# Three-product F32R for two experts, rows on one partition and a new order of work in a two-layer decoder kernel

## The chip, the cores and the metric

One Trainium2 chip, all 8 cores. Each core runs the same program on its own 4 of the 32 sequences, without talking to the others. The time is device microseconds of the slowest core, for one execution of the whole computation. In one core, TensorE (PE) multiplies matrices into PSUM, VectorE (DVE) and ScalarE (ACT) do elementwise work and read PSUM, GpSimd (POOL) does elementwise work in SBUF, and SyncE (SP) issues transfers. They run side by side and wait for one another on semaphores. Line numbers (L559) are those of the kernel before.

## The reference

Two decoder layers on x [32, 64, 128], six sublayers, each followed by a layer normalization:

```python
x = ln(x + linear_attention(x))                      # A: elu+1 features, 16 heads of 8
x = ln(x + causal_cross_attention(x, context))       # B: biases, scale 1/sqrt(8)
x = ln(x + moe(x))    # C: 2 shared experts (mean) + 4 routed, softmax gate, top 2;
                      #    expert = relu(x W1 + b1) W2 + b2, hidden 512
x = ln(x + rope_self_attention(x))                   # D: q, k with bias, rotary, causal
x = ln(x + relative_bias_attention(context, x))      # E: key mask, bias by distance
y = gelu(x W1 + b1) W2 + b2                          # F: one expert of 8 ...
x = ln(x + y * softmax(x Wr)[7])                     #    ... weighted by its router probability
```

Everything is float32. All six experts of C are computed for all tokens and weighted afterwards.

## The kernel before

A core holds 256 tokens as two tiles of 128 (T = 2); "tile 0" and "tile 1" go through each sublayer one behind the other. Activations are kept token by row (`x_new`) and, for products, transposed (`xT`); TensorE transposes by a product with the identity (`turn_x`), ScalarE copies the result (`take_xT`). The order of work is written by hand: each engine has its own program, and semaphores tie them. Nothing loops over data; each line of a program is issued once or a few times.

**Start (A).** SyncE issues the transfers in the order of use. `row` holds the bias rows; it is declared on 128 partitions, zeroed by GpSimd (L1245), and only then is partition 0 loaded (L275). TensorE runs seven fillers (`keep_busy`, products of zeros of 512 bf16 columns into an unused bank), opens the k and v sums with the bias rows (L314, L316), adds the k (L321) and v (L324) products, then q (L328), which waits for all of the second part of `pa`. VectorE copies v (`v_ones`, L877), then forms phi_k; the state products (L337) need both.

**Attention (B, D, E)** runs by `attention_body` on each engine: scores, row maximum, shift, exponential, transposes of the probabilities (L432), products with the values (L459, `attend`), division (`divide_heads`), transpose of the heads, output projection (L470). Fillers stand in TensorE's program in between. A normalization is statistics (`collect`), `variance`, a reciprocal root (`deviation`, on ScalarE by logarithm and exponential or on GpSimd by a power), `normalize`.

**Experts (C).** 24 blocks of 128 hidden columns. The first four run per tile (`hidden_half`, L550), the rest with both tiles at once (`hidden`, L559, 256 columns). ScalarE adds the bias and applies relu (`activate`, L792) into a ring of six buffers (`h`, which lies in `shifted`), and `output` (L575) adds the block's second product to the expert's bank, three blocks behind. The first products rotate over three banks (`h_bank`). VectorE works out the gate in ten steps (`gate_step`), adds up biases and experts in `y_C` (`add_sum_C`), and normalizes. The last three blocks' outputs run tile 0, then tile 1.

**C to D.** `open_rotated` puts the bias of q, k and their turned copies into four banks (L400), `project_rotated` adds the products (L383), VectorE multiplies by cos and sin (`rope_products`) and adds (`rope_sum`), ScalarE and GpSimd mask the keys.

**Layer F.** `first_tile` for tile 0, then tile 1; the router logits (`gate(1, t)`, L536) are a product with the normalized, transposed input. VectorE takes the maximum and shift (`router_shift`), GpSimd the exponential (`g_exp`, L1206), and `y_F` (L1129) closes with the router's weight.

GpSimd also adds the key mask of E to the bias table (`add_key_mask`, L1240), once the table has landed.

Of the kernel before, what the change touches and what calls it, by code (L numbers as in the profile page):

```python
# [38 lines left out]
HALF_BLOCKS = 4  # L39
START_FILL = 7  # L40
LAG = 3
C_BLOCKS, F_BLOCKS = (NS + NE) * FB, FB
EXPERTS = NS + NE + 1
# [5 lines left out]
def _columns(widths):  # L49
# [11 lines left out]
FIRST_A = PACK_A["wkv_lin"].stop  # L61
# [7 lines left out]
    ("D_bv", 1), ("D_bo", 1), ("cos", S), ("sin", S),  # L69
# [33 lines left out]
def build(nc, x, xT_in, ctxT_in, pack_a, pack_b, pack_c, rows, w_experts, b2_rows, rel_table, key_mask, out):  # L103
    with ExitStack() as ctx:
# [14 lines left out]
        row = sb("row", [P, WIDTH_ROWS])  # L119
# [55 lines left out]
        base_e = sb("base_e", [P, T, NR])  # L175

# [10 lines left out]
        def names(*which):  # L187
            return [sem(f"s_{n}") for n in which]

        s_pa_first, s_pa, s_pb, s_pc, s_rows, s_pb_first, s_x_in, s_xT_in, s_ctx_in, s_mask_in, s_out = names(  # L190
            "pa_first", "pa", "pb", "pc", "rows", "pb_first", "x_in", "xT_in", "ctx_in", "mask_in", "out")
        s_w_in = [sem(f"s_w_in{e}") for e in range(EXPERTS)]
        s_b2_in = sem("s_b2_in")
        s_nothing, s_row_zero, s_zeros, s_minus_half, s_const, s_base_e = names(
            "nothing", "row_zero", "zeros", "minus_half", "const", "base_e")
# [23 lines left out]
        s_sum_F = sem("s_sum_F")  # L219
        s_gate_mm, s_gate, s_gate_exp, s_b2_sum = names("gate_mm", "gate", "gate_exp", "b2_sum")  # L220
# [25 lines left out]

        y_sum = [ps_m[t][:, 384:384 + D] for t in range(T)]
# [13 lines left out]
        SHARED_SUM = NE + 2  # L261
        SUMS = SHARED_SUM + NE

        def step(f, j, t=T - 1):

            base = f * (C_BLOCKS + HALF_BLOCKS)
            return base + (t * HALF_BLOCKS + j if j < HALF_BLOCKS else j + HALF_BLOCKS) + 1

# [3 lines left out]
        def _(sp):  # L272
            sp.dma_start(xT_0[:], xT_in).then_inc(s_xT_in, 16)
            sp.wait_ge(s_row_zero, 1)
            sp.dma_start(row[0:1, :], rows).then_inc(s_rows, 16)  # L275
            sp.dma_start(pa[:, FIRST_A:], pack_a[:, FIRST_A:]).then_inc(s_pa, 16)
# [24 lines left out]
        def _(pe):  # L301
# [6 lines left out]
            def lin_project():  # L308
# [14 lines left out]
                for t in range(T):  # L323
                    mm = pe.matmul(ps_s[1][0][:, t * D:(t + 1) * D], xT_0[:, tok(t)], A("wkv_lin")[:, D:], start=False,  # L324
                                   stop=True, skip_group_check=True)
                mm.then_inc(s_lin_kv, 1)
                pe.wait_ge(s_pa, 16)
# [51 lines left out]
            def project_rotated(t, i):  # L379

                pe.wait_ge(s_xT, normed(LAYER_D.norm, t))
                for kind in range(2):
                    mm = pe.matmul(rotated[t][i][:, kind * P:(kind + 1) * P], W("D_w" + TURNED[i][kind]),  # L383
                                   xT[:, LAYER_D.norm, tok(t)], start=False, stop=True, skip_group_check=True)
                mm.then_inc(s_rotated[i], 1)
# [10 lines left out]
            def open_rotated(t, i):  # L396

                pe.wait_ge(s_rows, 16)
                for kind in range(2):
# [79 lines left out]
            def attention_body(lay, following=None):  # L479
# [18 lines left out]
                if following:  # L498
                    pe.matmul(ps_s[1][1][:], nothing[:].broadcast_to([P, P]), nothing[:].broadcast_to([P, 512]),
                              start=True, stop=True).then_inc(s_marked, 1)  # L500
                    keep_busy(ps_t[0], 1)
                else:
                    keep_busy(ps_t[0], 2 if lay is LAYER_B else 1)
                if lay is LAYER_E:
                    open_last(0)
                turn_heads(lay, 1)
                open_out(lay, 1)
                turn_x(n, 0)
# [12 lines left out]
                else:  # L521
                    if lay is LAYER_E:
                        gate(1, 0)
                    first_tile(0 if lay is LAYER_B else 1)
                    if lay is LAYER_E:
                        gate(1, 1)

            def gate(f, t):
                pe.wait_ge(s_xT, normed(1 + 3 * f, t))
                n, name = (NE, "C_gate") if f == 0 else (NR, "F_gate")  # L530
                to = (ps_gate if f == 0 else ps_m[t])[:, t * n:(t + 1) * n]
# [5 lines left out]

            def expert(f, j):
                return (j if f == 0 else C_BLOCKS) // FB

            def hidden_half(f, j, t):

                if j == 0:
                    pe.wait_ge(s_w_in[expert(f, 0)], 16)
                    pe.wait_ge(s_xT, normed(1 + 3 * f, t))
                if j == 3:
                    pe.wait_ge(s_h, step(f, 0, t))
                elif t:
                    pe.wait_ge(s_h, step(f, HALF_BLOCKS - 1, 0))
                pe.matmul(h_bank[j % 3][:, tok(t)], w1(expert(f, 0), j), xT[:, 1 + 3 * f, tok(t)],  # L550
                          start=True, stop=True).then_inc(s_mm1, 1)

            def hidden(f, j):

                e = expert(f, j)
                if j % FB == 0:
                    pe.wait_ge(s_w_in[e], 16)
                pe.wait_ge(s_h, step(f, j - 3))
                pe.matmul(h_bank[j % 3][:, 0:N], w1(e, j % FB), xT[:, 1 + 3 * f, :], start=True, stop=True)\  # L559
                    .then_inc(s_mm1, 1)  # L560

            def output(f, j, t):
# [8 lines left out]
                if first and group == NE - 1:  # L571

                    pe.wait_ge(s_sum_C[T - 1], SHARED_SUM)
                last = j % FB == FB - 1 and (f == 1 or j >= SHARED - 1)
                pe.matmul(acc_bank[group][t][:, t * D:(t + 1) * D], h[:, (f * C_BLOCKS + j) % RING, tok(t)],  # L575
                          w2(e, j % FB), start=first and t == 0 and group < NE, stop=last, skip_group_check=True)\
                    .then_inc(s_mm2[t], 1)

            def open_last(t):

                pe.wait_ge(s_b2_in, 16)
                pe.matmul(acc_bank[NE][t][:, t * D:(t + 1) * D], ones, b2[:, NS + NE, :], start=True, stop=False,
                          skip_group_check=True)

            def first_tile(f):

                for j in range(3):
                    hidden_half(f, j, 0)
                if f == 0:
                    gate(0, 0)  # L590
                output(f, 0, 0)
# [785 lines left out]
```

## Time and profile before

| | us |
|---|---|
| three runs | 91.18, 90.71, 91.07; median 91.07 |
| profiled execution: its own time | 90.18 |
| profiled execution: span, first to last instruction, slowest core | 88.0 |
| spans of the 8 cores | 87.2 to 88.0 |
| stages on core 2 | start and A to 14.9, B to 26.4, C to 49.4, to D's first shifted scores 58, D to 66.6, E to 78, F to 88 |

The span is what the rows cover; 2.2 us of the execution lie outside it. The page is of core 2, one of three cores at 88.0. Float32 products appear as two instructions each, so "x2" is one product. In views in order of time, durations of pipelined instructions overlap; the chain's pieces do not.

### The profile page before, as it was taken

The page shows a single profiled execution, that of the slowest core. Times are in us where ns is not written, and L with a number is a line of the kernel's source. Part 1 is how long each engine was busy: PE and PEld are TensorE (multiplying, and loading weights), DVE is VectorE, ACT ScalarE, POOL GpSimd, SP SyncE. Part 2 cuts the span into 40 slices and gives each one's busy share as a digit, 9 for nine tenths or more (in the row PEclk, how much of TensorE's full clock was granted, in tenths as well). Part 3 has the DMA queues.
Part 4 walks back from the last instruction along what each step waited for, and adds up shares of the span by engine and source line. Part 5 has one row for each costly group of instructions (what it writes and reads, how often), then busy time and mean ns, then how long its engine had stood idle before and what let it go on. Part 6 is the DMA issues. An engine that isn't in the chain of part 4 may idle for free.

```text
span 88.0 us, 1860 instructions; the slowest of 8 cores (87.2 to 88.0 us)
## 1 busy us (share of the span) xinstructions
PE 79.5 (90%) x692; PEld 58.8 (67%) x692; DVE 52.9 (60%) x162; ACT 47.8 (54%) x122; POOL 23.7 (27%) x32
## 2 busy tenths in 40 slices
PE   6999996999989999999999998999989899999900
PEld 2595463347959899999999985347852278778700
DVE  0205899798734049952102758697765998742870
ACT  4115076479345655646464226969754488554850
POOL 7401156000002695000000025995000000227810
PEclk9999999999999999999999999999999999999999
DMA  1789899999995000000000000000000000000002
GB/s 13 129 220 257 229 281 272 300 346 331 255 134 205 2 0 0 4 0 0 7 0 0 0 0 0 0 0 7 0 0 0 0 0 7 0 0 0 0 0 60
DMA packets 3049, 6.73 MB, mean 77 GB/s; under 512 B 353, under 2 KB 1633, under 8 KB 3042
## 3 DMA queue, kind: packets, MB, share of 16 engines
q1 hardware_dynamic: 2754, 6.44, 27.4%
q10 hardware_dynamic: 288, 0.20, 0.7%
q8 instruction: 5, 0.08, 0.4%
q14 instruction: 2, 0.02, 0.0%
HBM read 6.50 MB, written 0.13 MB: 75 GB/s over the span
## 4 chain that ended last, share of the span: by engine, by line
PE 76%; DVE 11%; ACT 5%; issue 2%; POOL 2%; ACTq 0%; POOLq 0%
PE ps_s L559 10%; PE ps_m L459 7%; PE ps_s L575 6%; PE ps_s L418 5%; PE ps_s L305 4%; PE ps_t L432 4%; PE ps_m L575 4%; PE ps_s L550 3%; PE ps_t L575 3%; DVE row_max L987 3%; PE ps_m L470 3%; PE ps_m L305 2%; POOL g_exp L1206 2%; DVE heads L931 2%; DVE shifted L1001 2%
## 5 line engine op out<-in xcount | busy, mean ns | idle before, releaser
L792 ACT ACTIVATE shifted<-ps_s,pc 128x256 f32<-128x256 f32 (+1 forms) x36 | 14.5, 426 | 11.4 <-PE ps_s L559 7.6
L1189 POOL TENSOR_TENSOR rstd<-var_eps,minus_half 128x1 f32<-128x1 f32 x7 | 4.1, 584 | 48.5 <-DVE var_eps L944 48.5
L559 PE MATMUL ps_s<-xT,w_ff 128*128 128x256 f32 x40 | 11.9, 380 | 0.0
L987 DVE TENSOR_REDUCE row_max<-ps_s 128x16 f32<-128x1024 f32 x6 | 7.3, 1220 | 1.8 <-PE ps_s L418 1.7
L575 PE MATMUL ps_s<-w_ff,shifted 128*128 128x128 f32 x48 | 8.0, 280 | 0.0
L1001 DVE TENSOR_TENSOR shifted<-ps_s,row_max 128x512 f32<-128x512 f32 x12 | 7.7, 685 | 0.2
L575 PEld LDWEIGHTS ps_s<-w_ff,shifted 128*128 128x128 f32 x48 | 7.4, 191 | 0.6
L753 ACT ACTIVATE probs<-shifted 128x512 f32<-128x512 f32 x9 | 5.5, 631 | 2.4 <-DVE shifted L1001 2.3
L559 PEld LDWEIGHTS ps_s<-xT,w_ff 128*128 128x128 f32 x40 | 6.1, 192 | 0.0
L432 PE MATMUL ps_t<-pa,probs 128*128 128x128 f32 x36 | 5.7, 281 | 0.2
L432 PEld LDWEIGHTS ps_t<-pa,probs 128*128 128x128 f32 x36 | 4.0, 140 | 2.3 <-ACT probs L753 1.9
L550 PE MATMUL ps_s<-xT,w_ff 128*128 128x128 f32 x32 | 5.4, 291 | 0.1
L418 PE MATMUL ps_s<-k_heads_B,qT 64*64 64x512 f32 x32 | 4.8, 610 | 0.7 <-ACT qT L737 0.4
L1240 POOL TENSOR_TENSOR rel_keys<-rel,key_neg 128x1024 f32<-128x1024 f32 x2 | 4.7, 2358 | 1.7 <-DMA rel<-in_rel_table 1.7
L575 PEld LDWEIGHTS ps_m<-w_ff,shifted 128*128 128x128 f32 x32 | 4.8, 191 | 0.4
L575 PE MATMUL ps_m<-w_ff,shifted 128*128 128x128 f32 x32 | 4.9, 274 | 0.0
L305 PE MATMUL ps_s<-nothing 128*128 128x512 bf16 x10 | 4.0, 554 | 0.9 <-POOL nothing L1244 0.9
L550 PEld LDWEIGHTS ps_s<-xT,w_ff 128*128 128x128 f32 x32 | 4.2, 191 | 0.6 <-ACT shifted L792 0.4
L575 PE MATMUL ps_t<-w_ff,shifted 128*128 128x128 f32 x32 | 4.5, 280 | 0.1
L575 PEld LDWEIGHTS ps_t<-w_ff,shifted 128*128 128x128 f32 x32 | 4.1, 191 | 0.3 <-ACT shifted L792 0.3
L1094 DVE SCALAR_TENSOR_TENSOR y_C<-ps_m,g_weights,y_C 128x128 f32<-128x128 f32 x4 | 1.2, 347 | 4.5 <-PE ps_m L575 4.5
L772 ACT COPY probsT<-ps_t 128x512 f32<-128x512 f32 x6 | 3.5, 587 | 0.7 <-PE ps_t L432 0.4
(185 smaller groups left out, 165.3 us busy)
## 6 DMA issues: line engine op xcount, KB each, us to landing
w_ff<-in_w_experts SPq DMA_DIRECT2D x7, 512.0 KB, 12.9
pc<-in_pack_c SPq DMA_DIRECT2D x1, 605.0 KB, 10.8
rel<-in_rel_table SPq DMA_DIRECT2D x2, 256.0 KB, 17.1
b<-in_b_rows SPq DMA_DIRECT2D x1, 448.0 KB, 17.3
pb<-in_pack_b SPq DMA_DIRECT2D x1, 289.5 KB, 5.4
pa<-in_pack_a SPq DMA_DIRECT2D x1, 204.5 KB, 4.9
pb<-in_pack_b SPq DMA_DIRECT2D x1, 128.5 KB, 4.8
xT<-in_xT SPq DMA_DIRECT2D x1, 128.0 KB, 3.0
```

The source lines that it names most:

```text
L305: pe.matmul(bank_[:], nothing[:].broadcast_to([P, P]), nothing[:].broadcast_to([P, 512]), start=True, stop=True)
L418: mm = pe.matmul(ps_s[t][half][batch(b), :], q[rows_, batch(b)], k_heads[lay.name][rows_, t * BT + b, :, :], start=False, stop=True, skip_ ...
L432: mm = pe.transpose(ps_t[half][:, i * P:(i + 1) * P], probs[:, t, first:first + 2, :], ident)
L459: mm = pe.matmul(ps_m[t][batch(b), i * 2 * HV:(i + 1) * 2 * HV], probsT[:, t, i, batch(b)], v_heads[lay.name][:, t * BT + b, i, :], start= ...
L550: pe.matmul(h_bank[j % 3][:, tok(t)], w1(expert(f, 0), j), xT[:, 1 + 3 * f, tok(t)], start=True, stop=True).then_inc(s_mm1, 1)
L559: pe.matmul(h_bank[j % 3][:, 0:N], w1(e, j % FB), xT[:, 1 + 3 * f, :], start=True, stop=True)\
L575: pe.matmul(acc_bank[group][t][:, t * D:(t + 1) * D], h[:, (f * C_BLOCKS + j) % RING, tok(t)], w2(e, j % FB), start=first and t == 0 and g ...
L753: act.activation(probs[:, t, some, :], shifted[:, t, some, :], ACT.Exp, scale=HD**-0.5 if lay is not LAYER_E else 1.0).then_inc(s_exp, 1)
L792: act.activation(h[:, k % RING, some], h_bank[j % 3][:, some], ACT.Relu if f == 0 else ACT.Gelu, bias=W("C_b1" if f == 0 else "F_b1")[:, j ...
L987: dve.tensor_reduce(row_max[:, t, :], ps_s_tile[t][:].rearrange("p (h k) -> p h k", k=S), AX.X, ALU.max)\
L1001: dve.tensor_tensor(shifted[:, t, some, :], ps_s[t][half][:].rearrange("p (h k) -> p h k", k=S), row_max[:, t, some].unsqueeze(2).broadcas ...
L1240: pool.tensor_tensor(rel_keys[:, t, :, :], rel[:], key_neg[:, t, :].unsqueeze(1).broadcast_to([P, H, S]), ALU.add)\
```

## The change

1. **Rows on one partition.** `row` becomes [1, WIDTH], no memset and no wait on it; `open_last` reads one row of `b2`. At the start six fillers instead of seven; the second part of `pa` comes in two transfers, q's weights first; the v bias products come behind the v products; VectorE forms phi_k ahead of `v_ones`.
2. **F32R.** For routed experts 1 and 2 (blocks 12 to 19) the first layer is three F32R products: high part of the weights by high part of the input, low by high, high by low. VectorE makes the parts (`split_weight`, `split_input`); GpSimd's `add_key_mask` waits for them.
3. **Order in C.** Blocks 0 to 7 and 20 to 23 run per tile. VectorE adds the shared experts before the gate's steps 2 to 9. ScalarE's `deviation(2, 0)` stands between its tile-1 activations.
4. **C to D.** The first rotated bias is added by VectorE in the rope product (`D_bk_columns`), the other `open_rotated` stand between the products; rope sums follow their products, `rope_sum(1, 1)` behind D's first maximum.
5. **Layer F's router for tile 1** is worked out from the sum before normalization, transposed by a second product (`turned_sum`), with weights whose mean is taken out (`centre_gate`), and scaled by `rstd` in the shift.
6. The fillers inside `attention_body` go, except those in the hand-over from D to E; in B, `normalize(1, 0)` stands ahead of `divide_heads(1)`.

```diff
 PE, start
-                for t in range(T):
-                    pe.matmul(ps_s[1][0][:, t * D:(t + 1) * D], ones, R("bkv_lin")[:, D:], start=t == 0, stop=False,
-                              skip_group_check=True)
...
-                pe.wait_ge(s_pa, 16)
+                pe.wait_ge(s_pa_q, 16)
 PE, attention_body
-                if lay is not LAYER_E:
-                    keep_busy(ps_m[0], 2 if lay is LAYER_B else 3)
                 turn_probs(lay, 0, 0)
-                keep_busy(ps_m[1], 1)
                 turn_probs(lay, 0, 1)
-                keep_busy(ps_m[1], 1)
...
-                    keep_busy(ps_t[0], 1)
+                    centre_gate()
 PE, hidden
+                if e in SPLIT:
+                    n, block_ = SPLIT.index(e), slice(j % FB * P, (j % FB + 1) * P)
+                    to = h_bank[(step(0, j) - 1) % 3][:, 0:N]
+                    pe.wait_ge(s_w_lo, n + 1)
+                    pe.wait_ge(s_x_lo, T)
+                    pe.matmul(to, w_hi[:, n, block_], x_hi[:], start=True, stop=False)
+                    pe.matmul(to, w_lo[:, n, block_], x_hi[:], start=False, stop=False)
+                    pe.matmul(to, w_hi[:, n, block_], x_lo[:], start=False, stop=True).then_inc(s_mm1, 1)
+                    return
 PE, C
+            def first_tile_C():
+                for j in range(APART):
+                    if j >= LAG:
+                        output(0, j - LAG, 0)
+                    hidden_half(0, j, 0)
+                    if j == 1:
+                        project_out(LAYER_B, 1)
+                    if j == 5:
+                        gate(0, 0)
+                turn_x(1, 1)
+                for j in range(APART - LAG, APART):
+                    output(0, j, 0)
...
+                for j in range(TOGETHER, TOGETHER + LAG):
+                    hidden_half(0, j, 0)
                     for t in range(T):
                         output(0, j - LAG, t)
+                hidden_half(0, C_BLOCKS - 1, 0)
+                for j in range(TOGETHER, C_BLOCKS):
+                    output(0, j, 0)
+                for j in range(TOGETHER, C_BLOCKS):
+                    hidden_half(0, j, 1)
+                    if j == C_BLOCKS - 2:
+                        output(0, TOGETHER, 1)
+                for j in range(TOGETHER + 1, C_BLOCKS):
+                    output(0, j, 1)
 PE, C to D
-            open_rotated(0, 0)
+            turn_x(2, 0)
             open_rotated(0, 1)
+            project_rotated(0, 0)
+            project_rotated(0, 1)
             open_rotated(1, 0)
-            turn_x(2, 0)
+            turn_x(2, 1)
             open_rotated(1, 1)
-            project_rotated(0, 0)
-            turn_x(2, 1)
-            project_rotated(0, 1)
             project_rotated(1, 0)
             project_rotated(1, 1)
 PE, F
+            def centre_gate():
+                pe.wait_ge(s_minus_mean, 1)
+                pe.matmul(ps_t[0][:, 0:NR], ident, W("F_gate"), start=True, stop=False)
+                pe.matmul(ps_t[0][:, 0:NR], minus_mean[:], W("F_gate"), start=False, stop=True)\
+                    .then_inc(s_centred_mm, 1)
+            def turned_sum():
+                pe.matmul(ps_s[1][1][:, 0:P], W("E_wo"), headsT[:, 1, :], start=False, stop=True)\
+                    .then_inc(s_turned_sum_mm, 1)
+            def gate_raw():
+                pe.wait_ge(s_turned_sum, 1)
+                pe.matmul(logits_F[1], turned_y[:], gate_centred[:], start=True, stop=True).then_inc(s_gate_mm, 1)
 ACT, C
+                for t in range(T):
+                    for j in range(TOGETHER, C_BLOCKS):
+                        if t and j == TOGETHER + 2:
+                            deviation(2, 0)
+                        activate(0, j, t=t)
 DVE
+            def split_weight(e):
+                n = SPLIT.index(e)
+                dve.wait_ge(s_w_in[e], 16)
+                dve.tensor_copy(w_hi[:, n, :], w_ff[:, e, 0:F]).then_inc(s_w_hi, 1)
+                dve.wait_ge(s_w_hi, n + 1)
+                dve.tensor_tensor(w_lo[:, n, :], w_ff[:, e, 0:F], w_hi[:, n, :].bitcast(F32), ALU.subtract)\
+                    .then_inc(s_w_lo, 1)
...
-                normalize(2, 0, y_C[:, 0, :])
-                variance(2, 1)
+                            variance(2, t)
+                                normalize(2, 0, y_C[:, 0, :])
+                rope_products(0, 0)
+                rope_sum(0, 0)
                 normalize(2, 1, y_C[:, 1, :])
 POOL
+                pool.wait_ge(s_x_lo, T)
...
-            pool.memset(row[:], 0.0).then_inc(s_row_zero, 1)
+            pool.wait_ge(s_rope_q, T)
```

`split_input(t)` does the same as `split_weight` for `xT` into `x_hi` and `x_lo`.

## Rows read from the trace of the kernel before

**Rows 1.** The page's chain that ended last: shares by engine and line.
```profile
PE 76%; DVE 11%; ACT 5%; issue 2%; POOL 2%; ACTq 0%; POOLq 0%
PE ps_s L559 10%; PE ps_m L459 7%; PE ps_s L575 6%; PE ps_s L418 5%; PE ps_s L305 4%; PE ps_t L432 4%; PE ps_m L575 4%; PE ps_s L550 3%; PE ps_t L575 3%; DVE row_max L987 3%; PE ps_m L470 3%; PE ps_m L305 2%; POOL g_exp L1206 2%; DVE heads L931 2%; DVE shifted L1001 2%
```

**Rows 2.** Stages, core 2: length; busy PE, PEld, DVE, ACT, POOL; clock; DMA.
```profile
14.90:26.40 11.50, 10.84 (x117) 6.83 (x119) 8.55 (x17) 6.75 (x18) 0.60 (x1) 1.00 0.99 296
26.40:49.40 23.00, 22.94 (x164) 21.50 (x163) 9.03 (x35) 12.35 (x30) 5.23 (x3) 1.00 0.02 6
```

**Rows 3.** Core 2 in order of time: start, duration, instruction, [idle before].
```profile
0.75 0.85 POOL L1245 MEMSET row<- 128x900 f32 x1
...
0.88 3.17 PE L305 MATMUL ps_s<-nothing 128*128 128x512 bf16 x7 [0.88 <-POOL nothing L1244]
...
4.18 0.74 PE L314 MATMUL ps_t<-row 128*128 128x128 f32 x4
...
7.11 0.70 PE L328 MATMUL ps_m<-xT,pa 128*128 128x256 f32 x2 [0.85 <-DMA pa<-in_pack_a]
```

**Rows 4.** Core 6 in order of time, same view.
```profile
3.84 1.06 PE L314 MATMUL ps_t<-row 128*128 128x128 f32 x4
...
5.55 0.92 PE L321 MATMUL ps_t<-pa,xT 128*128 128x128 f32 x4
...
6.96 0.42 DVE L877 COPY v_ones<-ps_s 128x256 f32<-128x256 f32 x1 [2.71 <-PE ps_s L324]
...
7.73 0.52 PE L337 MATMUL ps_s<-v_ones,phi_k 64*128 64x144 f32 x4
```

**Rows 5.** The chain in order of time: start, duration, what.
```profile
47.56 1.78 PE ps_t L575 x16
...
54.52 1.19 PE ps_s L418 x8
...
58.04 0.60 PE ps_m L305 x2
...
59.13 0.22 PE ps_m L305
```

**Rows 6.** Transfers: KB each, us from issue to landing.
```profile
pa<-in_pack_a ACTq DMA_DIRECT2D x1, 128.0 KB, 3.9
```

**Rows 7.** The chain again, 25 to 35 us.
```profile
25.91 0.49 PE ps_m L470 x2
...
27.26 0.22 PE ps_m L536 x2
...
29.03 0.91 PE ps_s L550 x6
...
33.95 0.43 PE ps_s L559 x2
...
34.83 0.43 PE ps_s L559 x2
```

**Rows 8.** Groups by shape, 14.9 to 49.5 us: busy us, mean ns.
```profile
L1240 POOL TENSOR_TENSOR rel_keys<-rel,key_neg 128x1024 f32<-128x1024 f32 x2 | 4.7, 2358 | 0.8 <-DMA rel<-in_rel_table 0.8
...
L1001 DVE TENSOR_TENSOR shifted<-ps_s,row_max 128x512 f32<-128x512 f32 x4 | 2.6, 686 | 0.1
...
L1048 DVE TENSOR_TENSOR g_probs<-g_exp,g_inv 128x8 f32<-128x8 f32 x1 | 0.7, 691 | 0.0
```

**Rows 9.** Core 2 in order of time, 40 to 59 us.
```profile
49.70 0.29 ACT L726 ACTIVATE log_var<-mean_var,eps 128x1 f32<-128x1 f32 x1 [1.63 <-DVE mean_var L940]
...
51.56 0.35 DVE L951 TENSOR_SCALAR x_new<-y_C,mean_var,rstd 128x128 f32<-128x128 f32 x1 [0.67 <-POOL rstd L1189]
```

**Rows 10.** Core 2 in order of time, 59 to 88 us.
```profile
81.82 1.65 POOL L1206 TENSOR_TENSOR g_exp<-base_e,g_shifted 128x8 f32<-128x8 f32 x1 [0.85 <-DVE g_sum L1075]
...
82.38 1.11 PE L575 MATMUL ps_t<-w_ff,shifted 128*128 128x128 f32 x8
...
84.14 0.35 DVE L1129 SCALAR_TENSOR_TENSOR y_F<-ps_t,g_probs,x_new 128x128 f32<-128x128 f32 x1
```

More of the change, by code:

```diff
@@ new lines, in feed_forward_C @@
+            def feed_forward_C():
+                for j in range(APART):
+                    if j >= LAG:
+                        output(0, j - LAG, 1)
+                    hidden_half(0, j, 1)
+                    if j == 2:
+                        gate(0, 1)
+                for j in range(APART, TOGETHER):
+                    hidden(j)
+                    for t in range(T):
+                        if t or j - LAG >= APART:
+                            output(0, j - LAG, t)
+                for j in range(TOGETHER, TOGETHER + LAG):
+                    hidden_half(0, j, 0)
@@ new lines, in feed_forward_C, with first_tile_F, feed_forward_F @@
+                for j in range(TOGETHER + 1, C_BLOCKS):
+                    output(0, j, 1)
+            def first_tile_F():
+                for j in range(3):
+                    hidden_half(1, j, 0)
+                    if j == 1:
+                        gate_raw()
+                output(1, 0, 0)
+                hidden_half(1, 3, 0)
+                turn_x(4, 1)
+                open_last(1)
+                for j in range(1, F_BLOCKS):
+                    output(1, j, 0)
+            def feed_forward_F():
+                for j in range(F_BLOCKS):
+                    hidden_half(1, j, 1)
+                for j in range(F_BLOCKS):
+                    output(1, j, 1)
@@ L875, in lin_features @@
             def lin_features():
+                for t in range(T):
+                    dve.wait_ge(s_lin_exp, t + 1)
+                    dve.scalar_tensor_tensor(phi_k[:, t, :], exp_k[:, t, :], 1.0, relu_k[:, t, :], ALU.min, ALU.add)\
+                        .then_inc(s_phi_k, 1)
                 dve.wait_ge(s_lin_kv, T + 1)
@@ L1012, in attention_body @@
                     maximum(lay, t)
+                    if lay is LAYER_D and t == 0:
+                        rope_sum(1, 1)
                     for half in range(HALVES):
@@ L1097, in feed_forward_C @@
             def feed_forward_C():
-                for step in range(2, GATE_STEPS):
-                    gate_step(step)
                 shared_bias()
@@ L1102, in feed_forward_C @@
                     start_sum_C(t)
+                dve.wait_ge(s_mm2[T - 1], SHARED)
+                for t in range(T):
+                    add_sum_C(t, 1, acc_bank[0][t][:, t * D:(t + 1) * D], 1.0 / NS)
+                for step in range(2, GATE_STEPS):
+                    gate_step(step)
                 dve.wait_ge(s_gate, GATE_STEPS)
@@ L1169, in _ @@
             attention_body(LAYER_B)
+            for e in SPLIT:
+                split_weight(e)
+            for t in range(T):
+                split_input(t)
             for n in range(2):
@@ L1251, in _ @@
             make_constants()
+            pool.memset(minus_mean[:], -1.0 / D).then_inc(s_minus_mean, 1)
             add_output_bias(LAYER_B)
@@ L1320, in arrays @@
         part[f"D_b{n}_turned"] = part[f"D_b{n}"][:, turned]
+    part["D_bk_columns"] = column(np.concatenate([part["D_bk"], part["D_bk_turned"]], 1))
     for layer in "BDE":
```

254 lines of the change are left out of this document (144 added, 110 removed).

## The prediction

> **What bounds the kernel now.** I read the chain on the page first: TensorE carries 76% of what ended last, VectorE 11% [rows 1]. That only says that TensorE is near; where it decides has to be read stage by stage. The table by stage shows the difference: in the feed-forward C (26.4 to 49.4 us) TensorE is busy 22.94 of 23.00 us, while in attention B it is 10.84 of 11.50, and that includes fillers [rows 2]. So C is a stage in which saved TensorE work is saved time; the attention stages are chains of hand-overs; and two ends remain to be read in the order of time: the start, and the router at the end.
>
> The start differs by core. On core 2 the product for q waits for the second part of `pa` until 7.11 us [rows 3]. On core 6 nothing waits there: its first four float32 products of bias rows take 1.06 us where core 2 takes 0.74, and the four k products behind them still 0.92. The first seven fillers (3.17 us, so more than 0.4 each) also take twice the 0.22 us of a later one: the lower of the two clock levels, 1.2 GHz for 2.4, at which on core 6 the work goes on to about 6.2 us [rows 3, 4, 5]. Both cores end at 88.0 us, so a gain counts only if both have it.
>
> **The sum, step by step.** Times are on the clock of the old profile. Minus is a gain.
>
> *Start.* The 0.85 us memset of `row` goes, and with it the wait of SyncE: the row transfer leaves at about 1.1 us instead of behind the memset's end at 1.60 [rows 3]. One filler (0.43 us) goes, the v bias products (four, about 0.9 us at the lower clock) move behind the v products, and q's weights come in a transfer of their own, ahead of the rest. The later transfers leave as before, since the saved wait pays for the extra issue. The first part of `pa` takes 3.9 us from an issue at 0.7 [rows 6]. So on core 6 the k products start about 0.9 us sooner (4.65 for 5.55), but v and its bias still end at 6.7, because the same twelve products stand ahead and run slowly until about 6.2; `v_ones` starts at 6.75 for 6.96, the state product at 7.2 for 7.73 [rows 4]. Gain 0.5. On core 2 the same walk gives 1.0, as the wait at 7.11 goes. Bounds: 0.2 (only the `v_ones` step) to 1.0. I take −0.5, the slower core.
>
> *Attention B to C.* Fillers leave; in B each stood where the next product waited for ScalarE or VectorE anyway, so they hide behind the copies: 0. Normalizing tile 0 ahead of dividing tile 1's heads makes `x_new` 0.4 sooner and the heads 0.45 later; TensorE starts its unbroken run with `hidden` at 25.9 and takes the output projection in between, instead of starting at 25.91 with that projection [rows 7]. Worth 0.
>
> *C's idle.* Before, 25.91 to 49.34 is 23.4 us. A block (one hidden product for both tiles, two output products) repeats every 0.88 us (33.95 to 34.83); 24 make 21.1. Two gates (two products of 0.22 at most each), a projection and a transpose, at the same 0.1 an instruction, make 1.1 more [rows 5, 7]. The 1.2 left is refilling: after the wait for tile 1's input at 29.03, at the fourth block of each tile, at the entry. With eight blocks of tile 0 alone (3.5 us, with the gate until 29.5), tile 1's input, which came at 29.03 before, is late no more, and three banks in rotation remove the stall at the fourth block. Only the entry and the gates keep their refill, about 0.4. I take −0.8 (−0.4 to −1.0).
>
> *F32R.* Eight blocks replace one float32 product (two instructions, 0.43 us) by three F32R products of 256 columns. The trace has no F32R row. From below: a single-instruction sweep at the filler's rate, 0.22 us for 512 columns, so 0.11 each and 0.33 in all, −0.10 a block. From above: each costs what one of the two float32 instructions costs, 0.215, so 0.65, +0.22 a block. An F32R product is one instruction like the filler, so I take −0.8 for eight; the range goes to +1.75. ScalarE, busy 12.35 of 23.00 us in C, has room for blocks of 0.77 [rows 2, 5, 7].
> By the Trainium skill, "FP8 and Floating Point Precision", section TensorE Precision Notes, true float32 is four passes and the reduced form reads each word once; that would make three such products 0.33 us, and −0.8.
>
> *The splits* are eight VectorE instructions, none above the 0.69 us of a 512-element one: at most 5.5 us, between 28.3 and 34, in a stage where VectorE is busy 9.03 of 23.00 us [rows 2, 8]. The first use is block 12, at about 37: 0. If that cover went, it would cost its lateness one to one. The key mask (two of 2.36 us on GpSimd) now starts behind them, at about 31, and ends at 35.6; its first reader is the seed in layer D's body, which begins behind 58: 0 [rows 5, 8].
> The one clash in the trace is `g_probs`, 0.69 us for 8 elements under the running key mask [rows 8]. The Trainium skill, "SBUF — State Buffer", section Who interferes with whom, calls this an exclusive lock between GpSimd and a VectorE instruction with two SBUF inputs. By it the mask would push VectorE's sums of biases by up to 4.7 us; they are needed from about 42 on, so its price here is still 0.
>
> *C to D.* Let E be the end of C's work if nothing stalls (49.34 before, 47.56 + 1.78). Tile 0's last expert now ends 1.76 us ahead of E. Before, its last output ended at 48.66 (five of the eight behind 47.56), and sum, statistics and mean took 1.04 us to ScalarE's logarithm at 49.70 [rows 9]. ScalarE runs that deviation ahead of tile 1's last two activations, so these come only at E−0.2, and TensorE ends at about E+0.75: a new stall. Against it: `open_rotated(0,0)` goes (its bias joins the first rope product), the others move behind the transpose. So the transpose of tile 0 is at E+0.9 (before E+1.3). Tile 1's sums start 0.7 later, with rope products ahead of its normalize: `x_new` at E+2.75, before 51.56, E+2.2. Then transpose, two rotated products (0.9), masks (0.54): scores at E+5.3, before 54.52, E+5.2 [rows 5, 9]. `rope_sum(1,1)` now stands behind the first maximum: +0.2 for the shift. The fillers ahead of the first transposes of D (0.60 in the chain at 58.04) [rows 5] end up to 0.16 late before; they go. Together +0.15 (−0.4 to +0.7).
>
> *D to E.* `centre_gate` (two products of 8 columns, four short instructions, 0.45) takes the place of a 0.22 filler while TensorE waits for the heads: 0. GpSimd's key masking for E waits for the rope, some 0.3 later, and has the whole body of D as cover: 0; without cover, 0.3.
>
> *Router at the end.* Before, the second `g_exp` starts at 81.82, ends at 83.47, and with three VectorE steps lets `y_F` start at 84.14, though TensorE ended at 83.49 [rows 10]. Now the logits come from the unnormalized sum, scaled afterwards: the second shift is ready at 80.0 and `g_exp` follows the first one, 81.0 to 82.65; the same three steps (0.67 us from its end to `y_F`) and tile 0's `y_F` in VectorE's queue ahead of them lead to 83.4. TensorE gets three small products more, but loses the gate before tile 1: ends at 83.2. Gain 0.7 (0.2 to 0.8), now bounded by GpSimd and VectorE.
>
> Sum: −0.5 −0.8 −0.8 +0.15 −0.7 = −2.65 us. Span 88.0 becomes 85.35; the profiled execution had 90.18 around it (2.2 outside), so it becomes 87.5; the median of the runs is 0.9 above that execution, and 91.07 becomes 88.4.
>
> **Rivals.**
> 1. *F32R runs at the pace of the float32 instructions.* +1.75 instead of −0.8: 91.0, no change. For it: both operands are 32 bits wide, and no row denies it. Chance 0.07.
> 2. *The clock falls* (slower). Removing fifteen fillers opens gaps in three attention stages. Place: one attention body. Its transposes of probabilities and its products with the values are 4% + 7% of the chain over three bodies, 9.7 us, so 3.2 us a body [rows 1]; at the lower level these double: +3.2, so 91.6. It decides once more than 2.65 us of products on the chain run at the lower level. Against: even without six fillers (1.3 us) TensorE would be busy 9.5 of 11.5 us in B, where it was granted 1.00 [rows 2, 5]. The Trainium skill, "TensorE: Matmul & The Clock Gate", Part 1, says that the default is throttled and activity releases it; that speaks against this edit. Chance 0.06.
> 3. *The hand-overs give half back.* The deviation in ScalarE's order and the later tile 1 cost 0.7 instead of 0.15, the start gives 0.2, C's idle 0.4: −1.4, so 89.6. Speaks for it: these are hand-overs in a row, worked out on paper. Chance 0.22.
> 4. My forecast, −2.65: 88.4, its own range 87.4 to 89.1. Chance 0.65.
>
> **Numbers.** A measurement of this kernel tells about 0.5% (0.45 us) from no change. The range 87.3 to 90.0 holds cases 3 and 4 and cuts off 1 and 2 (0.13) and some tail. Faster: 3 and 4, 0.87, and no more as 3 has an edge: 0.86. Same: most of 1: 0.06. Slower: case 2 and the high half of 1: 0.08.
>
> **What would show it.** Starts of the 256-column blocks 0.78 apart where F32R is used and 0.88 elsewhere; no wait between 26 and 33; ScalarE's tile-1 activations at the end of C behind the logarithm, with TensorE waiting about 0.7; first state product near 7.2 on the slowest core; the second `g_exp` directly behind the first and `y_F` about 0.7 nearer to the start of layer F; granted clock 1.00 in 14 to 26 and 58 to 78. The prediction is wrong if an F32R product takes over 0.14 us, or if a level of 0.5 shows in an attention stage.

## The result and the profile after

| | before | after |
|---|---|---|
| median, four executions each | 90.89 us | 94.2 us |
| lowest to highest | 90.41 to 91.18 | 94.04 to 94.28 |
| ratio, 95% interval | | 1.0372 (1.0324 to 1.0421) |
| span of the profiled execution | 88.0 us | 92.4 us (its own time 94.25) |

The kernel became 3.7% slower, where 88.4 us had been forecast and 90.0 was the top of the range. Executions in which the cores of one die ran disturbed are left out of the ratios here and below, and of the medians of the experiments.

The first view to open is the spans by core of the changed kernel (span, mean granted TensorE clock):

```profile
core 0: 92.4 us, clock 0.970
core 1: 90.9 us, clock 0.986
core 2: 90.8 us, clock 1.000
core 3: 90.8 us, clock 0.985
core 4: 92.0 us, clock 0.971
core 5: 86.9 us, clock 0.992
core 6: 87.1 us, clock 0.993
core 7: 87.1 us, clock 0.993
```

All cores run one program, and before they ended within 0.8 us of each other. Now there are three groups: 87, 91 and 92 us. Three cores are up to a microsecond faster than before; the time is that of the others. Something that the program does not decide by itself splits them, and its place is found by setting core 0 beside core 5 at the start (start, duration, instruction):

```profile
3.55 1.22 PE L330 MATMUL ps_t<-row 1*128 1x128 f32 x4
4.70 1.22 PE L334 MATMUL ps_t<-pa,xT 128*128 128x128 f32 x4
...
6.70 1.22 PE L340 MATMUL ps_s<-row 1*128 1x128 f32 x4
...
9.00 0.85 PE L353 MATMUL ps_s<-v_ones,phi_k 64*128 64x144 f32 x4
...
11.66 0.71 PE L361 MATMUL ps_m<-state,phi_q 128*64 128x144 f32 x8
```

The same instructions on core 5:

```profile
3.55 0.71 PE L330 MATMUL ps_t<-row 1*128 1x128 f32 x4
4.19 0.71 PE L334 MATMUL ps_t<-pa,xT 128*128 128x128 f32 x4
...
5.28 0.71 PE L340 MATMUL ps_s<-row 1*128 1x128 f32 x4
...
6.54 0.52 PE L353 MATMUL ps_s<-v_ones,phi_k 64*128 64x144 f32 x4
...
8.18 0.81 PE L361 MATMUL ps_m<-state,phi_q 128*64 128x144 f32 x8
```

Both start the bias products at 3.55 and wait for nothing; core 0 takes nearly twice as long for each group and stays there until about 11.6 us. It is at the lower of the two levels (1.2 GHz for 2.4) for 8 us longer. Before, the slowest cores had left it at about 6.2 us [rows 4]. That costs 3.5 us (11.66 against 8.18). Cores 5 to 7 take 0.71 to 0.85 us for their first group of bias products, so they rise before or inside it; the other five take 1.21 or 1.22, the whole group at the lower level. "1*128 1x128" is the shape of the changed bias products: one row of stationary and one row of moving operand, where [rows 4] had 128.

Cores 0 and 4 lose another stretch. The page's line of the granted clock, 40 slices of the span, and 56 to 62 us on core 0 (length; busy PE, PEld, DVE, ACT, POOL; clock):

```profile
PEclk9999999999999999999999996699999999999995
```

```profile
56.00:62.00 6.00, 5.57 (x40) 3.04 (x44) 2.92 (x7) 3.18 (x11) 2.48 (x4) 0.72 0.00 0
```

This is the entry of layer D, right behind six more one-row products (`open_rotated`, L426, in three pairs that start at 52.38, 54.10 and 55.27); the level is 0.52 in 56 to 57 us and 0.50 in the two behind it. In the same stretch core 1 was granted 1.00. The chain that ended last has moved only a little in its shares:

```profile
PE 69%; DVE 18%; ACT 6%; issue 3%; POOL 2%; ACTq 0%; DVEq 0%; POOLq 0%
```

against 76% and 11% [rows 1]. Nothing in it says "clock": the lost time is spread over every TensorE piece up to 11.6 us.

### The profile page after: what moved, and what is told of

Read it like the earlier page. It is cut to its first block, busy times and chain, and to the rows that moved or that the text cites. A ratio compares the mean times of both kernels' runs of the same rounds, so it can differ in the third digit from the quotient of the medians.

```text
span 92.4 us, 1925 instructions; the slowest of 8 cores (86.9 to 92.4 us)
## 1 busy us (share of the span) xinstructions
PE 82.2 (89%) x704; PEld 61.1 (66%) x704; DVE 58.7 (64%) x171; ACT 50.1 (54%) x132; POOL 23.4 (25%) x32
## 4 chain that ended last, share of the span: by engine, by line
PE 69%; DVE 18%; ACT 6%; issue 3%; POOL 2%; ACTq 0%; DVEq 0%; POOLq 0%
PE ps_s L596 7%; PE ps_s L444 7%; PE ps_s L630 7%; DVE row_max L1095 5%; PE ps_s L321 4%; PE ps_t L630 4%; PE ps_m L630 4%; PE ps_m L485 4%; DVE shifted L1109 2%; PE ps_t L458 2%; ACT probs L839 2%; PE ps_m L496 2%; PE ps_s L614 2%; PE ps_m L403 2%; DVE x_new L1050 2%
## 5 line engine op out<-in xcount | busy, mean ns | idle before, releaser
L879 ACT ACTIVATE shifted<-ps_s,pc 128x128 f32<-128x128 f32 (+1 forms) x44 | 16.6, 396 | 10.2 <-PE ps_s L596 6.2
L596 PE MATMUL ps_s<-xT,w_ff 128*128 128x128 f32 x64 | 11.3, 279 | 0.0
L596 PEld LDWEIGHTS ps_s<-xT,w_ff 128*128 128x128 f32 x64 | 9.1, 192 | 0.2 <-ACT shifted L879 0.2
L630 PE MATMUL ps_s<-w_ff,shifted 128*128 128x128 f32 x48 | 8.8, 284 | 0.1
L630 PE MATMUL ps_t<-w_ff,shifted 128*128 128x128 f32 x32 | 5.3, 292 | 0.3 <-ACT shifted L879 0.3
L630 PEld LDWEIGHTS ps_m<-w_ff,shifted 128*128 128x128 f32 x32 | 4.3, 190 | 0.1
L1367 POOL TENSOR_TENSOR k_heads_B<-kT_E,pa 128x2048 f32<-128x2048 f32 x1 | 3.6, 3632 | 1.6 <-DVE qkT L1090 1.6
L1050 DVE TENSOR_SCALAR x_new<-ps_m,mean_var,rstd 128x128 f32<-128x128 f32 x6 | 2.4, 407 | 2.1 <-ACT rstd L806 1.3
L1035 DVE BATCH_NORM_STATS2 stats<-ps_m 128x6 f32<-128x128 f32 x6 | 1.8, 299 | 3.0 <-PE ps_m L496 2.8
```

Of the source, the lines that this page charges most:

```text
L596: pe.matmul(h_bank[(mine - 1) % 3][:, tok(t)], w1(expert(f, j), j % FB), xT[:, 1 + 3 * f, tok(t)], start=True, stop=True).then_inc(s_mm1, 1)
L879: act.activation(h[:, k % RING, some], bank_[:, some], ACT.Relu if f == 0 else ACT.Gelu, bias=W("C_b1" if f == 0 else "F_b1")[:, j:j + 1]) ...
L1050: dve.tensor_scalar(x_new[:, n, t, :], y, mean_var[:, t, 0:1], rstd[:, t, :], ALU.subtract, ALU.mult)\
```

## The experiments

Two theories stood after the result. **A**: six fillers at the start are too few. **B**: products with one row do not count as work for the clock, at the start and at D's entry. Twelve kernels were run; those of 1 to 4, 5 to 8 and 9 to 12 shared a chip and the runs of the kernel before (medians 90.22, 90.39, 90.39). Ratios are against those runs; a difference in us between two kernels is one of their medians, also across chips. "Kernel 2" is that of experiment 2, and so on.

**1. Seven fillers in the changed kernel.**

```diff
-START_FILL = 6
+START_FILL = 7
```

> The changed kernel with seven start fillers instead of six, nothing else. Theory A (six fillers are too little work to raise the clock): the clock rises by 6.5 us on all cores, as in the kernel before, and the time falls from 94.2 to about 90.3, since the three cores of the changed kernel that did rise early had spans of 87. Theory B (products of a single row do not count as work, the filler's count does not matter): some cores still stay at 1.2 GHz until 11 to 13 us, the time stays at 93 to 94.

Measured: 94.5 us, ratio 1.045 (1.038 to 1.052). In the profiled execution three cores still rise late (3, 6 and 7: 91.2 to 92.5), and two that rose early fall at D's entry (2 and 4: 90.2). A falls for the start.

**2. Bias rows on 128 partitions in the changed kernel**, all else kept.

```diff
-row = sb("row", [1, WIDTH_ROWS])
+row = sb("row", [P, WIDTH_ROWS])
...
+pool.memset(row[:], 0.0).then_inc(s_row_zero, 1)
...
+sp.wait_ge(s_row_zero, 1)
...
-... ones, b2[0:1, NS + NE, :]
+... ones, b2[:, NS + NE, :]
```

> The changed kernel with the bias rows back on 128 partitions, with the memset and the wait for it; six fillers stay. Theory B (single-row products keep the clock low): early rise on all cores, about 90. Theory A: late rise on some cores, 93 to 94. Under both, four open-rotated instructions take 0.45 us again instead of 0.64, if it is the single row that makes them slow, and the gates 0.23 instead of 0.31.

Measured: 88.48 us from two executions, ratio 0.981 (0.977 to 0.985); spans 85.1 to 86.3, all cores rise by about 6.2 us, and none falls at D's entry. Against the changed kernel that is 1.037 / 0.981 = 1.057: about 5 us of its 94.2 hang on the row count alone, and the rest of the change is worth 1.7 us.

**3. The kernel before with `row` on one partition**, without the memset and the wait on it, and with one row of `b2`; seven fillers.

```diff
-row = sb("row", [P, WIDTH_ROWS])
+row = sb("row", [1, WIDTH_ROWS])
```

> The kernel before with the bias rows on one partition, no memset, no wait; seven fillers stay. Theory B: some cores stay low until 11 us or more, the time rises from 90.9 to about 94. Theory A: the clock rises early and the time stays within 0.5 us of 90.9: the earlier row transfer against single-row products that take 0.05 us more each.

Measured: 93.83 us, ratio 1.040 (1.038 to 1.043). In the profiled execution five cores rise late, at about 9 to 10 us (spans 91.7 to 91.9), and three early (89.7 to 89.8). All eight fall at D's entry, where the eight products of `open_rotated` stand together with one transpose between them (stretch on core 4, columns as above):

```profile
51.40:54.70 3.30, 3.30 (x17) 3.30 (x17) 1.51 (x5) 1.54 (x5) 1.05 (x1) 0.51 0.00 0
```

TensorE has no gap in it: 3.30 of 3.30 us busy, and yet the level is the lower one. The edit makes the kernel before slower too; nothing else of the change is needed.

**4. The kernel before with six fillers.**

```diff
-START_FILL = 7
+START_FILL = 6
```

> The kernel before with six start fillers instead of seven, nothing else. Theory A: some cores rise late and the time goes to about 94. Theory B: no change, within 0.5 us of 90.9.

Measured: 90.28 us, ratio 0.9998 (0.997 to 1.002). The filler is worth nothing either way.

**5. One-row products at the start alone**, from kernel 2.

```diff
-pe.matmul(ps_t[t][:, 0:D], ones, R("bkv_lin")[:, 0:D], ...
+pe.matmul(ps_t[t][:, 0:D], ones[0:1], R("bkv_lin")[0:1, 0:D], ...
```

and the same for v.

> The changed kernel with `row` on 128 partitions (as in the run rows on 128), but the eight bias products of the start read one partition of it; all later bias products read 128. If a one-row product counts as too little work wherever it stands, only the start is hit: the clock rises late (after 8 us) on several cores, the median is about 1.5 to 2.5 us above the run with rows on 128 (88.3 to 88.7), so 90 to 91, and no core falls at layer D's entry. If the loss was made at D's entry alone, the time is 88.3 to 88.7 and the rise stays at 4 to 6 us.

Measured: 91.53 us, ratio 1.0145 (1.009 to 1.020), 3.1 us over kernel 2. In its profile five of eight cores span 89.3 to 91.7, three 85.6 to 86.0; no core falls at D. The first bias products and the fillers behind the state products, on core 4 of kernel 2:

```profile
3.46 1.22 PE L331 MATMUL ps_t<-row 128*128 128x128 f32 x4
...
7.95 0.82 PE L322 MATMUL ps_s<-nothing 128*128 128x512 bf16 x3
```

The same on core 7 of kernel 5:

```profile
3.55 1.22 PE L331 MATMUL ps_t<-row 1*128 1x128 f32 x4
...
10.27 1.46 PE L322 MATMUL ps_s<-nothing 128*128 128x512 bf16 x3
```

Both begin at the lower level; kernel 2's core has left it at the fillers, kernel 5's has not. On cores 0 and 6 the row had also landed late (TensorE waited 1.10 and 1.56 us for it), so the profile's slowest spans overstate the effect; the median comes from executions with slowest spans of 89.5 to 90.0.

**6. One-row products in `open_rotated` alone**, from kernel 2.

```diff
-R("D_b" + TURNED[i][kind]), ones,
+R("D_b" + TURNED[i][kind])[0:1], ones[0:1],
```

> The changed kernel with `row` on 128 partitions, but the six bias products of open_rotated at layer D's entry read one partition; the start reads 128. If one-row products fail to hold the clock, the start is like the run with rows on 128 (rise at 4 to 6 us), and some or all cores show the lower level for about 3.4 us at 50 to 60 us: the time is 1 to 3 us above 88.3 to 88.7. If the fall there came only with a late start, the time is 88.3 to 88.9.

Measured: 89.83 us, ratio 0.997 (0.993 to 1.002), 1.35 us over kernel 2 (1.5 by the ratios). The start is early on all cores. In the profiled execution one core falls, core 2 (span 87.5); core 3 (85.7) does not:

```profile
51.60:55.00 3.40, 3.40 (x14) 2.03 (x18) 1.14 (x3) 2.05 (x7) 1.54 (x2) 0.50 0.00 0
```

```profile
51.60:55.00 3.40, 3.38 (x35) 1.56 (x34) 2.14 (x4) 2.52 (x9) 2.21 (x3) 1.00 0.00 0
```

Both places are real and apart: 3.1 and 1.35 us.

**7. No F32R**, from kernel 2.

```diff
-SPLIT = (NS + 1, NS + 2)
+SPLIT = ()
```

> The changed kernel with rows on 128 partitions and no expert split: all blocks of C are one float32 product for the first layer; the four splits of the weights are left out, those of the input still run. The traces' block period of 0.88 us against 0.80 over eight blocks says that it becomes slower by about 0.6 us (88.9 to 89.3), if C is bound by TensorE throughout. If the saved time is given back behind C (ScalarE's logarithm, VectorE), it is within 0.2 us of 88.3 to 88.7.

Measured: 88.92 us, 0.44 over kernel 2; the intervals overlap (ratio 0.983, 0.980 to 0.987). Within C the traces show the gain: C lasts 25.98 to 49.63 on core 3 here and 25.64 to 48.67 on core 4 of kernel 2, 23.65 against 23.03: 0.62 us for eight blocks.

**8. Three experts split**, from kernel 2.

```diff
-SPLIT = (NS + 1, NS + 2)
+SPLIT = (NS, NS + 1, NS + 2)
```

> The changed kernel with rows on 128 partitions and three routed experts split instead of two. Twelve blocks at 0.80 instead of eight: 0.3 us faster than 88.3 to 88.7, if the splits (1.1 us more on VectorE, then ready at about 31.6) come ahead of the first use at 33.6 and the key mask (ending some 1.1 us later) is still not waited for. Rival: the later key mask blocks VectorE's sums past their need, and it is the same or slower.

Measured: 88.05 us, ratio 0.979 (0.971 to 0.988); C lasts 25.88 to 48.59, 22.71 us, another 0.32 less. Of the versions that compute everything it is the fastest, 2.3 us under the kernel before, though its lead over kernel 2 lies inside the intervals.

**9. The deviation behind tile 1's activations**, from kernel 2.

```diff
-                        if t and j == TOGETHER + 2:
-                            deviation(2, 0)
                         activate(0, j, t=t)
+                deviation(2, 0)
```

> The changed kernel with rows on 128 partitions, and ScalarE's deviation of tile 0 moved behind tile 1's last two activations. The stall of 0.84 us at the end of C goes: TensorE's last product of C ends at about 47.8 (core with a late rise) instead of 48.67, the logarithm starts about 0.3 later. If the stall itself was paid, the scores of layer D start 0.8 us earlier. If, as I believe, tile 0's x_new is what the transpose waits for next, they start 0.1 to 0.4 us earlier and the time falls by as much (88.1 to 88.5 where the run with rows on 128 has 88.3 to 88.7).

Measured: 88.75 us, ratio 0.982 (0.979 to 0.986): no gain. The deviation is the smaller part of the 0.84 us in the expectation. Kernel 2, core 4, at the end of C:

```profile
46.73 0.30 PEld L631 LDWEIGHTS ps_t<-w_ff,shifted 128*128 128x128 f32 x2 [0.20 <-ACT shifted L880]
...
47.08 0.30 ACT L805 ACTIVATE log_var<-mean_var,eps 128x1 f32<-128x1 f32 x1
...
47.92 0.56 PEld L631 LDWEIGHTS ps_t<-w_ff,shifted 128*128 128x128 f32 x4 [0.44 <-ACT shifted L880]
47.92 0.75 PE L631 MATMUL ps_t<-w_ff,shifted 128*128 128x128 f32 x4 [0.25 <-ACT shifted L880]
48.51 0.27 PE L379 MATMUL ps_t<-pa,x_new 128*128 128x128 f32 x1
```

From 46.74 to the end of C at 48.67 TensorE issues ten instructions, 1.1 us at the 0.11 of an instruction elsewhere, in 1.93 us: 0.8 us are lost. Only 0.25 of it shows as idle time, as the drawn-out durations of pipelined products cover the rest. In kernel 9 (core 5, whose blocks lie 0.21 later) C ends at 48.61, so 0.27 us of the loss is back; the wait then stands in front of the transpose, for tile 0's `x_new`:

```profile
47.50 1.11 PE L631 MATMUL ps_t<-w_ff,shifted 128*128 128x128 f32 x6
...
47.96 0.28 ACT L805 ACTIVATE log_var<-mean_var,eps 128x1 f32<-128x1 f32 x1
...
48.92 0.33 PE L379 MATMUL ps_t<-pa,x_new 128*128 128x128 f32 x1 [0.31 <-DVE x_new L1050]
```

**10. The attention fillers put back**, from kernel 2.

```diff
+                if lay is not LAYER_E:
+                    keep_busy(ps_m[0], 2 if lay is LAYER_B else 3)
                 turn_probs(lay, 0, 0)
+                keep_busy(ps_m[1], 1)
                 turn_probs(lay, 0, 1)
+                keep_busy(ps_m[1], 1)
```

> The changed kernel with rows on 128 partitions, and the eleven fillers at the head of the attention bodies put back (four in B, five in D, two in E; 0.22 us each). If they stood where TensorE waited anyway, and the clock holds without them, the time is the same within 0.3 us. If they stood partly on the path, as the 0.60 us of fillers in the chain before D's first transposes suggested, it is slower by 0.1 to 0.5 us. If they were needed for the clock, a core that fell without them would be faster with them; no core fell in the run with rows on 128, so no gain is expected.

Measured: 88.89 us, ratio 0.983 (0.980 to 0.986). Within the intervals the same. These eleven fillers cost nothing that the runs can tell, and the clock did not need them: in the two profiled executions no core fell in an attention stage with or without them.

**11. Kernels 8 and 9 together.**

> Both edits on rows on 128 partitions: three routed experts split, and the deviation behind tile 1's last activations. If their gains add, 0.3 plus 0.1 to 0.4 us under the run with rows on 128: 87.7 to 88.1, and a span of about 85.4 on the slowest core.

Measured: 88.7 us, ratio 0.981 (0.978 to 0.984), between 88.33 and 89.42. No better than kernel 8 or 2. In the profiled execution seven cores span 84.8 to 86.2, and one, core 6, whose clock rose at about 8.5 us, 87.4. There the row landed late:

```profile
4.40 1.22 PE L331 MATMUL ps_t<-row 128*128 128x128 f32 x4 [0.78 <-DMA row<-in_rows]
```

So one late rise stands on record with 128-row products too, behind a gap of 0.78 us. The slowest core decides, so a chance of a microsecond in one core's rise hides gains of 0.3.

**12. No bias products at the start**, from kernel 2; the k and v biases are missing from its output.

```diff
-                for t in range(T):
-                    pe.matmul(ps_t[t][:, 0:D], ones, R("bkv_lin")[:, 0:D], start=True, stop=False)
...
-                    mm = pe.matmul(ps_s[1][0][:, t * D:(t + 1) * D], ones, R("bkv_lin")[:, D:], start=False,
-                                   stop=True, skip_group_check=True)
```

> The changed kernel with rows on 128 partitions, but the two bias rows of the start's k and v are left out of the sum, with their eight instruction pairs: after the six fillers TensorE has nothing until the k products, whose input lands at about 4.2 us. If a one-row product does no more for the clock than an idle engine, the clock rises here as late as with one-row products at the start (about 13 us on several cores), and the time is near the 91.3 to 92.1 of that run, less about 0.5. If it is the one-row products themselves that hold the clock down, or if fewer products suffice, the rise stays at 4 to 6 us and the time is 0.3 to 1 us under the 88.3 to 88.7 of rows on 128.

Measured: 88.06 us, ratio 0.975 (0.971 to 0.979), spans 85.2 to 85.6. TensorE even waits, and still all cores rise by about 6.4 us at the latest (core 4):

```profile
3.97 1.22 PE L332 MATMUL ps_t<-pa,xT 128*128 128x128 f32 x4 [0.35 <-DMA pa<-in_pack_a]
4.99 1.06 PE L335 MATMUL ps_s<-pa,xT 128*128 128x128 f32 x4
5.84 0.71 PE L339 MATMUL ps_m<-xT,pa 128*128 128x256 f32 x2
```

That sharpens B. What holds the clock down is not that the 128-row bias work is missing, since kernel 12 misses it as well; it is the time that TensorE spends on one-row products instead. It does not compare them with an idle engine for as long: the k products move up into their place (3.41 to 3.97 us, where the changed kernel's slow cores start them at about 4.70).

## Why the prediction was wrong

**The step that failed: the bias rows on one partition.** The prediction costed this part through the memset, SyncE's wait, a filler (0.43) and the position of the v bias, and let the products keep their duration and their effect. "Start: gain 0.5", "open_rotated(0,0) goes" and "the same twelve products stand ahead and run slowly until about 6.2" took for granted that a product of one row is, for the engine, a product of 128 rows. In its place: 3.1 us at the start (kernel 5), 1.35 us at D's entry (kernel 6), about 5.1 us with all rows (kernel 2 against the changed one, by the ratios). The remainder of about 0.7 was not divided further; the gate's and layer F's one-row products, and cores that are hit twice, may be in it. The rival "the clock falls" named the right resource and the wrong trigger: it put the danger in the removed fillers, without which no core of kernel 2 fell in an attention stage, and gave it 0.06. Its sign came, a level of 0.5 in an attention stage, but behind D's one-row products. The page of the profile could not have shown the effect, for no row of before has such a product. But the diff changed the shape of these products, and that had deserved a price from both sides.

Core 0 of the changed kernel was at the lower level up to 11.6 us without a gap in its work from 3.55 on. Its busy time in 0 to 14 us even exceeds that of core 5, 13.12 against 12.17 (columns as above; core 0 first):

```profile
0.00:14.00 14.00, 13.12 (x63) 7.72 (x63) 4.73 (x26) 3.27 (x8) 2.63 (x12) 1.00 0.79 201
```

```profile
0.00:14.00 14.00, 12.17 (x90) 6.88 (x94) 8.04 (x39) 5.74 (x15) 5.11 (x18) 1.00 0.81 210
```

Part of that is an effect of the low level, at which the same work takes longer; but a busy engine alone did not bring the rise. (The clock column reads 1.00 on both; ahead of the first rise it can't be used, and durations of equal instructions have to be compared.) The Trainium skill, "TensorE: Matmul & The Clock Gate", Part 1, says that the clock's default is the throttled one and that activity releases it. The traces agree in that every core starts at the lower level: its first fillers take more than 0.4 us each, later ones 0.22.

**The other steps** can be read from kernel 2, core 4, against core 6 of the kernel before; both rise at about 6.1 us. Cumulative lead, and each step. C is divided at the first `output` of block 8, the first into `ps_m` in the chain, behind which both kernels have the same products left but for F32R:

| | before | kernel 2 | lead | step | forecast |
|---|---|---|---|---|---|
| state product | 7.73 | 7.26 | 0.47 | −0.47 | −0.5 |
| start of TensorE's run into C | 25.88 | 25.64 | 0.24 | +0.23 | 0 |
| C, `output` of block 8 | 36.98 | 36.02 | 0.96 | −0.72 | −0.8 |
| C ends | 49.31 | 48.67 | 0.64 | +0.32 | −0.05 (F32R −0.8, new stall +0.75) |
| scores of D | 54.49 | 53.41 | 1.08 | −0.44 | −0.6 (the rest of C to D) |
| scores of E | 66.63 | 65.43 | 1.20 | −0.12 | 0 |
| `y_F` of tile 1 | 84.11 | 82.38 | 1.73 | −0.53 | −0.7 |

*Start.* Right in size with rows on 128; half of it is gone again at C.

*C's idle, −0.8: right, 0.72.* The chain from the start of the run to block 8 took 11.10 us before and 10.38 in kernel 2, and 10.38 as well without F32R (kernel 7, core 3):

```profile
36.98 0.44 PE ps_m L575 x4
```

```profile
36.02 0.44 PE ps_m L631 x4
```

*The end of C, +0.75: right in size, wrong in cause, 0.94.* Without F32R the rest of C takes 13.27 us (kernel 7) for 12.33 before. As a result C as a whole is no shorter there than before, 23.65 for 23.43. The prediction put the new stall down to the deviation in ScalarE's order; moving that gives back 0.27 (kernel 9). The other 0.67 belongs to the new order itself: tile 1's last four blocks now stand alone at the end, and their outputs wait for ScalarE's activations with nothing to do in between (the weight loads under experiment 9), where before 1.78 us of outputs stood there. That this order is the cause is read from the rows; no run changed it alone.

*F32R, −0.8: right mechanism, size 0.62.* Core 5 of the changed kernel, the chain around a block:

```profile
36.31 0.12 PE ps_s L610
36.43 0.12 PE ps_s L611
36.55 0.12 PE ps_s L612
36.66 0.45 PE ps_m L630 x4
37.11 0.12 PE ps_s L610
```

0.12 us a product, not 0.11, and a period of 0.80 for 0.88 [rows 7]: 0.08 times eight. By the Trainium skill, "FP8 and Floating Point Precision", section TensorE Precision Notes, float32 is four passes, and the reduced form reads the 4-byte word and truncates it. If that is one pass, 0.43 / 4 = 0.11 us a product is an estimate from that page, and the trace's 0.12 agrees up to 0.01.

*Splits and key mask, 0: right.* The splits end at 30.5. The key mask then sits on VectorE's sums (core 5):

```profile
31.45 1.72 DVE L1228 TENSOR_TENSOR b_sum<-b 128x128 f32<-128x128 f32 x1
33.21 2.53 DVE L1233 SCALAR_TENSOR_TENSOR y_C<-b_sum,x_new 128x128 f32<-128x128 f32 x2
```

```profile
30.67 4.72 POOL L1386 TENSOR_TENSOR rel_keys<-rel,key_neg 128x1024 f32<-128x1024 f32 x2 [3.63 <-issue]
```

`b_sum` took 0.28 us before, on the same core. This is the lock that the prediction cited from "SBUF — State Buffer" of the Trainium skill, section Who interferes with whom, and the trace agrees: `b_sum` and the two `y_C` end within 0.4 us of the two mask instructions. Here 1.4 us are lost on `b_sum` alone, and nobody waits for them.

*C to D behind the end of C, −0.6: 0.44.* With the stall above, the term of +0.15 came to +0.5. What kernel 9 saves at the end of C it waits again in front of the transpose, for tile 0's `x_new`. In the changed kernel itself the one-row rows cost something more even at full clock: the chain of core 5 has

```profile
48.61 0.64 PE ps_s L426 x4
49.25 0.66 PE ps_m L403 x4
```

where kernel 2 has 0.45 and 0.63.

*Router, −0.7: 0.53.* The second exponential follows the first, as foreseen, and its three VectorE steps end 0.8 us before they are needed; TensorE is now last (core 5 of the changed kernel):

```profile
81.43 1.11 PE L630 MATMUL ps_t<-w_ff,shifted 128*128 128x128 f32 x8
...
82.00 0.21 DVE L1208 TENSOR_SCALAR g_probs<-g_exp,g_inv 128x1 f32<-128x1 f32 x1
83.02 0.35 DVE L1273 SCALAR_TENSOR_TENSOR y_F<-ps_t,g_probs,x_new 128x128 f32<-128x128 f32 x1 [0.81 <-PE ps_t L630]
```

Without the failed step the sum would have been −1.7 for −2.65. That is 89.4 us, inside the range, and nearer to the rival of the lost hand-overs (89.6) than to the forecast. No single term makes the difference of 0.9; the largest are attention B to C (+0.23), the end of C (+0.19), F32R (+0.17) and the router (+0.17). Kernel 2 is at 88.5 with a kernel before at 90.2.

What stays open: why the same program rises early on some cores and late on others, and how many rows a product needs to count. Neither was tried. On record is that in the changed kernel the early cores had the higher level by the end of the first bias group and kept it through the later one-row products of the start, and that in kernel 2 cores which began that group at the lower level rose by about 6.2 us all the same.

## What to carry to other kernels

A bias added by a product with a single row can have a price that no busy share shows. Here rows zero-padded over all partitions avoided it; it was paid before the clock had risen and at the entry of a stage. Adding the bias elsewhere was not tried. When a diff changes the shape of TensorE's operands, price it even if the instruction count stays. A wait inside pipelined products hides in their durations: count instructions against time before calling a stretch busy. And when cores of one program end in groups, set the same instructions of a quick and a slow core side by side before looking at any wait.

## What the runs showed of the hardware

- With four one-row float32 products (eight instructions) among others TensorE stayed at 1.2 GHz up to 11.6 us on core 0 of the changed kernel, where core 5 ran at 2.4 GHz long before (3.5 us between them). With 128 rows all cores had risen by about 6.2 us (kernel 2), and by about 6.4 with these products left out (kernel 12).
- Eight one-row products nearly together at D's entry were followed by a fall of the clock on all eight cores (kernel 3; on core 4 to 0.51 for 3.3 us, with no gap in TensorE's work); six, in pairs between others, by such a fall on two cores of the changed kernel and on one of kernel 6.
- Four one-row instructions of 128 columns take 0.64 us at the full clock, against 0.45 with 128 rows.
- An F32R product of 256 columns, 128 rows: 0.12 us, against 0.43 for float32.
- GpSimd's table addition (2.4 us an instruction) stretched a 0.28 us VectorE instruction with two SBUF inputs to 1.72 us.
